# Two message-passing layers with experts on one core: the second sweep's node pipeline one turn shorter, the last weights loaded in the routing stage

## The edit

The layernorm of block i-3 is applied in the turn that adds the cell to x, no longer in the next one, so that the W1 rows work on block i-4 and the logits and stores on block i-5; the loop has one turn fewer. GpSimd's root follows in the same turn as its variance. TensorE's order becomes: h transposes, logits and flips, relation matmuls, sums 0, the logits' turning, r and z gates, back transposes, sums 1, W1 rows, sums 2, n gates, sums 3; VectorE and ScalarE are reordered to match (ScalarE's Gelu now stands behind its r and z Tanh). The `Wd` and `bd` loads move from the end of the sweep's block to the start of `route`'s block. Left out below are the lines whose indices alone change and the bodies of what moves.

```diff
-            turns(sp, turn, 5, tail=2)
-            sp.wait_ge(mix_step, 3 * NB)
-            for e in range(NE1):
-                sp.dma_start(m.Wd[:, e, :, :], io["Wd"][e].rearrange("(c p) d -> p c d", p=P)).then_inc(m.wd_in, 16)
-            sp.dma_start(m.bd, io["bd"].rearrange("(o e) d -> o e d", o=1).broadcast_to([P, NE1, D])
-                         ).then_inc(m.wd_in, 16)
+            turns(sp, turn, 4, tail=2)
             sp.wait_ge(stored, 32 * NB)
...
         @block.gpsimd
...
-                sweep, root = stages[0], stages[3]
+                sweep, root = stages[0], stages[2]
...
         @block.tensor
...
-                sweep, cell, back, norm, hid, logit = stages
+                sweep, cell, back, hid, logit = stages
...
-                if sweep:
-                    s.sums(pe, 0)
-                if logit:
-                    pe.wait_ge(lt_done, ltready.reg)
...
                 if hid:
                     pe.wait_ge(evacuated, tready.reg)
                     tready.up()
...
                         mm = pe.matmul(m.ps[:, REL, (2 + c) * P:(3 + c) * P], m.rel[0:R16, c * P:(c + 1) * P],
                                        m.acc1[0:R16, 2, at(i - 2)], start=True, stop=True)
                     mm.then_inc(rel_task, 1)
-                if hid:
-                    for half in range(2):
-                        if not first(i, 6):
...
-                if back:
-                    pe.wait_ge(mix_step, mixed.reg)
...
                 if sweep:
-                    s.sums(pe, 1)
-                if sweep and not last_sweep(i):
-                    s.sums(pe, 2)
+                    s.sums(pe, 0)
+                if logit:
+                    pe.wait_ge(lt_done, ltready.reg)
+                    ltready.up()
+                    pe.matmul(m.ps[:, TURN, 3 * P:3 * P + NE1], m.lt[0:NE1, :], m.ident[0:NE1, 0:NE1],
+                              start=True, stop=True).then_inc(lb_task, 1)
                 if cell:
                     pe.wait_ge(red, red_in.reg)
                     red_in.up()
...
                     mm.then_inc(rz_task, 1)
+                if back:
+                    pe.wait_ge(mix_step, mixed.reg)
+                    mixed.up(3)
+                    if logit:
+                        pe.wait_ge(logit_read, lread.reg)
+                        lread.up()
+                    for c in range(2):
+                        t = pe.transpose(m.ps[:, TURN, c * P:(c + 1) * P], m.gn[:, c, :], m.ident[:, :])
+                    t.then_inc(x_turned, 1)
+                if sweep:
+                    s.sums(pe, 1)
+                if hid:
+                    for half in range(2):
+                        if not first(i, 5):
+                            pe.wait_ge(rowed, hfree.reg)
+                            hfree.up()
+                        for k in range(4 * half, 4 * half + 4):
+                            for c in range(2):
+                                mm = pe.matmul(m.ps[:, HIDA + half, (k % 4) * P:(k % 4 + 1) * P],
+                                               m.W1[:, c, k * P:(k + 1) * P], tT[:, c, :], start=(c == 0), stop=(c == 1))
+                        mm.then_inc(hid_task, 1)
+                if sweep and not last_sweep(i):
+                    s.sums(pe, 2)
+                if cell:
                     if not first(i, 3):
                         pe.wait_ge(pre, n_free.reg)
...
         @block.vector
...
-                if sweep:
-                    s.add(v, 0, low)
                 if cell:
                     acc = m.acc1[:, 0:2, at(i - 2)]
                     v.wait_ge(rel_task, rl.reg)
...
+                if sweep:
+                    s.add(v, 0, low)
                 if logit:
...
-                if sweep:
-                    s.add(v, 1, low)
-                if more:
-                    s.one_hots(v, i + 1, 0)
                 if back:
                     xb = m.x[:, one(i - 3), :]
...
-                if norm:
-                    if not first(i, 5):
...
                     v.tensor_scalar(mv[:, 1:2], mv[:, 1:2], EPS, None, ALU.add).then_inc(varied, 1)
+                if sweep:
+                    s.add(v, 1, low)
+                if more:
+                    s.one_hots(v, i + 1, 0)
                 if more:
                     s.add(v, 2, high)
+                if back:
+                    if not first(i, 4):
+                        v.wait_ge(h_turned, kp.reg)
+                        kp.up()
+                    v.wait_ge(rooted, root.reg)
+                    root.up()
+                    v.tensor_scalar(hn.rearrange("p (o d) -> p o d", o=1), m.x[:, one(i - 3), :], mv[:, 0:1], rstd,
+                                    ALU.subtract, ALU.mult).then_inc(normed, 1)
...
     with nc.Block() as block:
+        @block.sync
+        def _(sp):
+            for e in range(NE1):
+                sp.dma_start(m.Wd[:, e, :, :], io["Wd"][e].rearrange("(c p) d -> p c d", p=P)).then_inc(m.wd_in, 16)
+            sp.dma_start(m.bd, io["bd"].rearrange("(o e) d -> o e d", o=1).broadcast_to([P, NE1, D])
+                         ).then_inc(m.wd_in, 16)
+
         @block.vector
```

More of the change, by code:

```diff
@@ L1178, in turn @@
                     sp.wait_ge(rowed, row_ready.reg)
-                    sp.dma_start(io["rows"][at(i - 6), 0:HID], m.hrow.rearrange("p k c -> p (k c)")).then_inc(stored, 16)
-                    sp.dma_start(io["rows"][at(i - 6), HID:ROW], m.x[:, one(i - 6), :].rearrange("p o d -> p (o d)")
+                    sp.dma_start(io["rows"][at(i - 5), 0:HID], m.hrow.rearrange("p k c -> p (k c)")).then_inc(stored, 16)
+                    sp.dma_start(io["rows"][at(i - 5), HID:ROW], m.x[:, one(i - 5), :].rearrange("p o d -> p (o d)")
                                  ).then_inc(stored, 16)
@@ L1214, in turn @@
                         s.gather_rows(g, 2 * p + 1)
-            turns(g, turn, 5, tail=1)
+            turns(g, turn, 4, tail=1)
             g.wait_ge(s.summed, s.ring_free.reg)
@@ L1254, in turn @@
                             t.then_inc(flipped, 1)
-                if sweep:
-                    s.sums(pe, 0)
-                if logit:
-                    pe.wait_ge(lt_done, ltready.reg)
-                    ltready.up()
-                    pe.matmul(m.ps[:, TURN, 3 * P:3 * P + NE1], m.lt[0:NE1, :], m.ident[0:NE1, 0:NE1],
-                              start=True, stop=True).then_inc(lb_task, 1)
                 if hid:
@@ L1323, in turn @@
                     s.sums(pe, 3)
-            turns(pe, turn, 5, tail=1)
+            turns(pe, turn, 4, tail=1)
         @block.scalar
@@ L1346, in turn @@
                 if logit:
-                    if not first(i, 7):
+                    if not first(i, 6):
                         act.wait_ge(stored, rfree.reg)
@@ L1354, in turn @@
                             "p (k c) -> p k c", k=4), ACT.Copy).then_inc(rowed, 1)
[L1355 to L1362, removed]
                 if cell:
@@ L1374, in turn @@
                     ins.then_inc(rz_read, 1)
+                if hid:
+                    for half in range(2):
+                        act.wait_ge(hid_task, hidden_in.reg)
+                        hidden_in.up()
+                        for k in range(4 * half, 4 * half + 4):
+                            ins = act.activation(m.H0[:, k, :], m.ps[:, HIDA + half, (k % 4) * P:(k % 4 + 1) * P],
+                                                 ACT.Gelu, bias=m.bf1[:, k:k + 1])
+                        ins.then_inc(gelued, 1)
                 if cell:
@@ L1380, in turn @@
                     ins.then_inc(tanhed, 1)
-            turns(act, turn, 5)
+            turns(act, turn, 4)
         @block.vector
@@ L1418, in turn @@
                     lg.up()
-                    v.tensor_tensor(m.logit1[:, one(i - 6), :], m.ps[:, TURN, 3 * P:3 * P + NE1].rearrange(
+                    v.tensor_tensor(m.logit1[:, one(i - 5), :], m.ps[:, TURN, 3 * P:3 * P + NE1].rearrange(
                         "p (o e) -> p o e", o=1), m.bg.rearrange("p (o e) -> p o e", o=1), ALU.add
                         ).then_inc(logit_read, 1)
-                if sweep:
-                    s.add(v, 1, low)
-                if more:
-                    s.one_hots(v, i + 1, 0)
                 if back:
@@ L1486, in _ @@
                 s.one_hots(v, 0, k)
-            turns(v, turn, 5, tail=1)
+            turns(v, turn, 4, tail=1)
 def route(nc, ctx, m, io):
```

## The computation

```python
x = x + gnn0(layernorm(x))     # relu(sum over in-edges of h[src] @ weight[type8] + bias)
x = x + ffn0(layernorm(x))     # shared MLP + top 2 of 4 experts
h = layernorm(x)               # second sweep from here
red = segment_sum(h[src] + relvectors[type16], dst)
x = x + gru_cell(red, h)       # r, z, n gates with w_ih, w_hh
t = layernorm(x)
H = gelu(t @ W1 + b1)          # 256 -> 1024
probs = softmax(H @ Wg + bg)   # 8 experts
e = argmax(probs)
x = x + probs[e] * (H @ Wd[e] + bd[e])
```

## The kernel as it stood

| | before |
|---|---|
| time, median of 3 runs | 1460.92 us (1457.93 to 1464.46) |
| profiled execution | 1465.34 us, span 1463.6 us |
| TensorE matmul busy | 1237.1 us (85%) |
| GpSimd busy | 887.9 us (61%) |
| VectorE, ScalarE busy | 560.7 us (38%), 350.5 us (24%) |
| 900 to 1000 us (second sweep) | TensorE busy 100.00 us, GpSimd 72.09 us in 75 instructions, granted clock 0.95 |
| 1260 to 1280 us | TensorE busy 0.00 us, 349 GB/s moved |
| gather of the second sweep (line 511, `h_table`) | 392 x 1001 ns, each 0.30 us behind the one before; median 2.8 us from issue to landing |
| reciprocal root on GpSimd (line 1212) | 0.58 us |
| load of one expert's `Wd` | median 11.9 us from issue to landing |

### Profiler output for the unedited kernel

How to read it: one execution, slowest core, us unless ns; L and a number is a source line. 1 busy time by engine, 2 the same in 40 slices (tenths; PEclk the granted TensorE clock), 3 DMA queues, 4 the chain that set the end, 5 groups by cost and what they waited for, 6 DMA issues and landing times. The chain is left out here.

```text
span 1463.6 us, 26890 instructions
## 1 busy us (share of the span) xinstructions
PE 1237.1 (85%) x8404; PEld 1085.8 (74%) x8404; DVE 560.7 (38%) x2008; ACT 350.5 (24%) x952; POOL 887.9 (61%) x935
## 2 busy tenths in 40 slices
PE   4367888888888888828999999999999999249997
PEld 4245666666776666627899999999999998148886
DVE  5333545455554544321243334333333332041221
ACT  8001222221222223320012222222222234102221
POOL 2777777777777772047777777777777720014442
PEclk8567999999998999955779999999999999659999
DMA  7421122222222221043334443443443421824553
GB/s 245 116 53 51 51 59 57 52 58 56 54 56 58 56 52 26 12 144 99 99 93 124 127 132 112 132 129 111 129 129 111 129 65 55 265 101 152 186 182 101
DMA packets 86558, 147.12 MB, mean 101 GB/s; under 512 B 32561, under 2 KB 57084, under 8 KB 86368
## 3 DMA queue, kind: packets, MB, share of 16 engines
q0 software_dynamic: 37504, 102.29, 24.4%
q1 hardware_dynamic: 48992, 44.05, 9.3%
HBM read 120.38 MB, written 25.49 MB: 100 GB/s over the span
## 5 line engine op out<-in xcount | busy, mean ns | idle before, releaser
L511 POOL DMA_INDIRECT region<-h_table,src_now x392 | 392.4, 1001 | 142.0 <-issue 108.6
L511 POOL DMA_INDIRECT work<-g_table,src_now x392 | 385.1, 982 | 119.0 <-issue 113.8
L538 PE MATMUL ps<-work 128*128 128x128 f32 x784 | 159.7, 323 | 113.1 <-DMA work<-g_table,src_now 84.9
L545 PE MATMUL ps<-region 128*128 128x48 f32 x1568 | 218.4, 296 | 33.0 <-DVE region L616 23.9
L545 PEld LDWEIGHTS ps<-region 128*128 128x128 f32 x1568 | 209.6, 213 | 38.2 <-DVE region L616 24.3
L538 PEld LDWEIGHTS ps<-work 128*128 128x128 f32 x784 | 115.0, 205 | 155.9 <-DMA work<-g_table,src_now 106.4
L639 DVE TENSOR_TENSOR region<-region,ps 128x128 f32 x392 | 113.0, 288 | 236.0 <-PE ps L538 191.2
L818 PE MATMUL ps<-work 128*128 128x256 f32 x400 | 120.5, 456 | 2.6 <-ACT work L935 2.6
L1673 PE MATMUL ps<-region,work 128*128 x512 | 116.5, 381 | 0.0
L645 DVE TENSOR_TENSOR region<-region,ps 128x96 f32 x98 | 25.0, 255 | 225.1 <-PE ps L548 220.7
L1673 PEld LDWEIGHTS ps<-region,work 128*128 128x128 f32 x512 | 95.6, 192 | 11.9
(11 more groups left out here) (236 smaller groups left out, 1677.0 us busy)
## 6 DMA issues: line engine op xcount, KB each, us to landing
rows<-work SPq DMA_DIRECT2D x25, 512.0 KB
region<-in_Wd SPq DMA_DIRECT2D x8, 1024.0 KB, 11.9
work<-g_table,src_now POOLq DMA_INDIRECT x392, 2.5
region<-h_table,src_now POOLq DMA_INDIRECT x392, 2.8
work<-in_xT SPq DMA_DIRECT2D x5, 640.0 KB, 8.9
h_table<-work SPq DMA_DIRECT2D x25, 128.0 KB, 1.8
rows<-x SPq DMA_DIRECT2D x25, 128.0 KB
x<-in_x SPq DMA_DIRECT2D x4, 640.0 KB, 11.1
```

The costliest lines, as they stand in the source:

```text
L511: g.indirect_dma_start(self.ring[:, j, :], None, self.table, bass.IndirectOffsetOnAxis(ap=self.m.src_now[:, j:j + 1], axis=0)).then_inc(se ...
L538: mm = pe.matmul(m.ps[:, k % 2, (j % SG) * P:(j % SG + 1) * P], self.ring[:, j, :], m.hot0[:, j % (2 * SG), :], start=True, stop=True)
L545: pe.matmul(m.ps[:, k % 2, c * GWIN:(c + 1) * GWIN], self.ring[:, j, c * P:(c + 1) * P], m.hot1[:, j, :], start=(j % SG == 0), stop=(j % S ...
```

## Expected

Bounds: the SyncE queue between sweep and routing, TensorE in the sweep. 1460.9 - 19.5 (loads) - 3 (drain, net) + 2 (steady turns) = 1440.4 us; predicted 1440 us, between 1431 and 1449 us.

## Timing with the edit

New time over old: 0.9839, so faster.

The changed kernel took 1436.59 us in the median (1433.85 to 1439.93, 4 runs) against 1459.43 us (1457.76 to 1464.46, 4 runs) measured beside it: ratio 0.9839, 95% interval 0.9805 to 0.9872, 22.8 us less. The profiled execution took 1437.04 us, its span is 1435.3 us.

What follows compares the result with a forecast made beforehand.

Steps and rivals of the forecast that it cites:

- The loads off the path: Between sweep and routing: moving the weight loads saves 21.4 us, about 2 us return for the last store's landing; gain 19.5 us.
- A drain turn of 8.6 us goes: End of the sweep: the shorter pipeline drops a drain turn of 8.6 us; net gain taken as 3 us.
- The refund: First turns: W1 rows and logits start one turn earlier, taking back part of the 8.6 us and leaving net 3 us.
- The steady turn grows by 0.1 us: Steady sweep turns: TensorE's work stays the same, GpSimd's new wait for the variance costs 0.1 us per turn, 2 us in all.
- GpSimd has 0.4 us to spare: Sweep turn: variance comes about 11.6 us in; sixteen gathers and the root make about 21.1 us, leaving GpSimd 0.4 us.
- The strongest way to the other side: Sweep: late variance makes GpSimd the bound, 20 turns grow by 1.2 us each, ending about 1464 us; slower given 0.02.
- The earlier relation matmuls release an addition that nothing on the path waits for: Sweep turn: relation matmuls ahead of sums 0 release their add earlier, which nothing on the path waits for; no gain counted.

## Afterwards

### Why the prediction was right in its time, and where its steps missed

The main cause of the gain is the SyncE queue. In the kernel before it held back the end of the sweep's block for 18.50 + 2.92 us while it issued the loads of the experts' weights, and every engine waited there: 22.43 us lay between the last row store and the first routing step. In the changed kernel, with the loads in the routing stage, it is 3.06 us. With the loads moved alone the kernel took 1444.91 us against 1462.58 us, 17.7 us less, where the whole change brought 22.8 us. The queue was held because the loads stood in a row: the first 1 MB load left it after 0.39 us, the fourth to eighth after 2.75 to 3.23 us each, about the 3.0 us in which 1 MB moves at the 353 GB/s of that stretch. The Trainium skill, "DMA: Bandwidth & Descriptors", section "Issuing engines are not separate DMA queues", says that the time a sequencer takes to initiate a DMA is usually small relative to the DMA itself. The first load agrees (0.39 us against a median of 11.8 us from issue to landing), the later ones don't.

Point by point:

- **The loads off the path: 21.4 us less 2 us for the last store's landing, 19.5 us.** Right. The trace shows 22.43 - 3.06 = 19.4 us; with the loads moved alone the medians show 17.7 us. Also right was that routing (29.2 us) is longer than the issues (20.9 us) and that the weights don't delay the experts: TensorE's first transposes there come 6.0 us behind routing's last conversion in both kernels.
- **A drain turn of 8.6 us goes, but the work it moved to the first turns gives most of it back, net 3 us.** The drain was about right: from turn 27 on, 30.2 us became 22.3 us, 7.9 us. The refund was mis-sized: about 5.6 us charged, 1.0 us seen (127.3 us to 128.4 us up to the start of turn 6). The term for drain and fill should have been 6.9 us. What failed was the assumption that the new order leaves the first turns alone. With the new order and the moved loads but the old pipeline length they took 124.9 us, at a granted clock of 0.75 where the old order had 0.67. So the order gave 2.4 us there and the moved work cost 3.5 us, less than the 5.6 us charged. For the shorter pipeline by itself, the order held, the 3 us were met: the sweep went from 601.2 to 598.2 us.
- **The steady turn grows by 0.1 us, 2 us in all.** About right in size (401.1 to 402.2 us over turns 6 to 23) and wrong in its parts. The turn grew by 0.29 us, 5.2 us over 18 turns; the weight loads of the relation matmuls now wait 0.17 us each turn, and the rest of the 0.29 us was not traced. But the turns in which the clock falls went from 9 to 6 of 18, which gives 4 us back. The prediction had no term for the clock in the steady turns; that its 2 us came near the 1.1 us measured is luck.
- **GpSimd has 0.4 us to spare, because it waits for the variance of the same turn, which comes 11.6 us into it.** The mechanism is there and stayed harmless, as weighed: the root starts 12.25 us into the turn, GpSimd waits 22.0 us in 18 turns for the variance, and TensorE waits 0.2 us in all for gathers between 775 and 1175 us. The spare time was added up wrongly: sixteen gathers of 1.0 + 0.3 us and a root of 0.58 us make 21.4 us, not 21.1, which leaves 0.1 us of the old turn. In the trace they take 20.6 us of a turn of 21.78 us, and the other 1.2 us is the wait for the variance. The strongest way to the other side, a turn longer by 1.2 us, did not come about.
- **The earlier relation matmuls release an addition that nothing on the path waits for.** Wrong as a valuation, and it hid the largest price in the change. Nothing on the path waits for the addition in the old order, where the W1 rows and two sums stand between the relations and the gates, nor in the changed kernel, but there only because the relation matmuls come early. In the new order the gates follow sums 0, and the step is needed: with the relation matmuls behind sums 0 again the kernel took 1479.34 us, slower than before the change (ratio 1.0113); TensorE idled 0.83 us in each turn and then ran some 4 us at the lower clock. The W1 rows' place between sums 1 and 2 is worth something too: with the two sums side by side the kernel took 1455.43 us, ratio 0.9972 to the kernel before against 0.9839 for the whole change.

The forecast, 1440.4 us, came near the measured 1436.59 us because the loads, about four fifths of the gain, were read from the right rows. The sweep's share was mis-sized: in the traces it gave 6.1 us where 1 us was forecast, and with the pipeline and the order changed and the loads left in their old place the kernel took 1458.12 us against 1462.58 us, 4.5 us less.

### What to carry to other kernels

Look at the end of each stage for a queue that still issues transfers for the next one: of eight 1 MB loads in a row the later ones held the issuing queue for some 3 us each, and a block that ends when all its queues have ended makes every engine pay. When TensorE's order in a full turn is changed, check each step whose input passes through another engine right before it, and price such a wait above its own length, because the clock may fall behind it: the order with 0.83 us of waiting took 2.24 us more per turn here. A pipeline with fewer turns saves its drain turn only as far as the work it moves to the first turns finds room there.

### What the runs showed of the hardware

Of eight 1 MB loads issued in a row, the first two left the SyncE queue after 0.39 and 0.58 us, the fourth to eighth after 2.75 to 3.23 us each, while 353 GB/s moved. At that rate 1 MB takes about 3.0 us, so the later loads leave the queue at the pace of the transfers.

A single wait of 0.83 us in a turn of 24 us, with TensorE otherwise busy, went together with a fall to the lower clock in every turn, for some 4 us; a wait of 0.68 us in another place did the same, and so did waits of 0.19 to 0.30 us for a gathered tile in six turns of the kernel with sums 1 and 2 side by side. The Trainium skill, "TensorE: Matmul & The Clock Gate", section "A second HAM failure mode: psum-queue depth-cycling", tells of a bf16 kernel in which short idle spots between groups of matmuls were frequent and the clock went up and down; the turns with a wait agree with that. But the clock also falls without any wait that the profile shows: in 9 of 18 turns of the kernel before, whose TensorE is busy for 400.00 of 400 us. With the new order it falls in 6 of 18 (one of them behind a wait of 0.25 us for a gather), and with sums 1 and 2 side by side in 12 of 18 (6 of them without a wait). Which property of the order decides that was not found.
